# Counting edges of a node pair: 8 columns for its first tile, the next pair's first node from one tile, PSUM banks by source block

**Trace summary.** The page is one execution under the profiler, slowest core; times in us unless marked ns, Lnnn a source line. Parts: engine busy times, 40 slices in busy tenths (PEclk is TensorE's granted clock), DMA queues, the critical chain, the costliest instruction groups (busy, mean ns, idle before and its releaser), DMA issues. The chain is left out here.

```text
span 4984.2 us, 77786 instructions
## 1 busy us (share of the span) xinstructions
PE 3333.6 (67%) x23929; PEld 2809.5 (56%) x23929; DVE 1916.7 (38%) x3588; ACT 1336.4 (27%) x1747; POOL 1626.2 (33%) x1634
## 2 busy tenths in 40 slices
PE   0399999999999999467535544545545555445376
PEld 0277777777777777356334544444444445444366
DVE  2866666666666666320611111111111111111400
ACT  0266666666666666200200000000000000000000
POOL 0000000000000000000057777777777777777100
PEclk9999999999999999789655555555555555555598
DMA  6022222222222222388022222222222222222396
GB/s 122 19 83 83 83 83 81 81 83 83 83 83 83 83 83 83 85 348 338 1 73 54 52 54 52 53 54 52 53 52 53 54 54 52 54 52 54 68 386 280
DMA packets 408941, 464.12 MB, mean 93 GB/s; under 512 B 337497, under 2 KB 352246, under 8 KB 389983
## 3 DMA queue, kind: packets, MB, share of 16 engines
q1 hardware_dynamic: 338080, 402.97, 24.5%
q0 software_dynamic: 51968, 53.32, 5.3%
q10 hardware_dynamic: 18560, 3.82, 0.4%
HBM read 351.74 MB, written 108.19 MB: 92 GB/s over the span
## 5 line engine op out<-in xcount | busy, mean ns | idle before, releaser
L570 POOL DMA_INDIRECT rows_space<-h_rows,idx x1624 | 1623.1, 999 | 2902.1 <-DVE idx L581 2407.3
L933 PE MATMUL ps_x<-win,edge_space 96*128 96x64 f32 x3248 | 688.9, 408 | 343.5 <-DVE edge_space L958 315.1
L940 PE MATMUL ps_ab<-rows_space 128*64 128x64 f32 x3248 | 375.4, 315 | 744.9 <-ACT rows_space L977 744.9
L933 PEld LDWEIGHTS ps_x<-win,edge_space 96*128 96x128 f32 x3248 | 668.2, 317 | 363.6 <-issue 286.5
L940 PEld LDWEIGHTS ps_ab<-rows_space 128*64 128x64 f32 x3248 | 354.3, 225 | 766.8 <-ACT rows_space L977 766.8
L1277 PE MATMUL ps_t<-tmp,hot_src 128*128 128x294 f16 x3248 | 694.7, 295 | 14.4 <-DVE tmp L1203 12.6
L1325 PE MATMUL ps_ab<-x,h_one 128*65 128x240 f32 x2842 | 693.3, 368 | 0.0
L977 ACT ACTIVATE rows_space<-rows_space 128x896 f32<-128x896 f32 x116 | 110.1, 949 | 2082.4 <-DVE rows_space L962 2082.4
L962 DVE TENSOR_TENSOR rows_space<-rows_space,ps_x 128x896 f32<-128x896 f32 x116 | 126.1, 1087 | 1210.3 <-DMA rows_space<-h_rows,idx 1210.3
L1387 ACT ACTIVATE x<-ps_x,stat 128x480 f32<-128x480 f32 (+1 forms) x725 | 534.2, 737 | 50.5 <-PE ps_x L1313 38.3
L1203 DVE TENSOR_SCALAR tmp<-tmp,edge_space 128x588 f16<-128x588 f16 x1624 | 507.2, 365 | 77.0 <-PE ps_t L1277 76.8
(11 more groups left out here) (183 smaller groups left out, 2167.5 us busy)
## 6 DMA issues: line engine op xcount, KB each, us to landing
ea<-ea_c SPq DMA_DIRECT2D x117, 448.0 KB, 4.2
arena<-edge_counts SPq DMA_DIRECT2D x30, 1500.0 KB, 11.1
edge_counts<-arena SPq DMA_DIRECT2D x15, 2940.0 KB, 10.2
arena<-edge_counts SPq DMA_DIRECT2D x30, 1440.0 KB, 11.2
edge_space<-edge_counts SPq DMA_DIRECT2D x28, 1500.0 KB, 11.1
edge_counts<-rows_space SPq DMA_DIRECT2D x14, 2940.0 KB, 9.0
edge_space<-edge_counts SPq DMA_DIRECT2D x28, 1440.0 KB, 11.2
drow<-rel_rows SPq DMA_DIRECT2D x116, 224.0 KB, 3.4
```

Source lines behind the costliest of these rows:

```text
L570: pool.indirect_dma_start(g[:, j, t, 0:width], None, table, bass.IndirectOffsetOnAxis(ap=idx[:, j, t:t + 1], axis=0)).then_inc(e[f"rows{j} ...
L933: last = pe.matmul(ps_x[:, t, :], lhs[:, j % 2, t * P:(t + 1) * P], win[:, j % 2, :], start=True, stop=True)
L940: last = pe.matmul(ps_a[0:W, 0:D], onehot[:, j % 2, t, :], weighted[:, t, :], start=(t == 0), stop=(t == G - 1))
```

**Starting point.**

| | us |
|---|---|
| timed, median of 3 | 5004.22 |
| profiled execution, its own time | 4986.01 |
| its span in the trace | 4984.2 |
| PE busy in 1000 to 2000 us | 983.77 |
| DVE busy in the same | 645.89 |
| ACT busy in the same | 642.95 |
| granted TensorE clock in the same, share of 2.4 GHz | 1.00 |

**Task.**

```python
h = jnp.maximum(_layernorm(x, axis=-1), 0.0)
# _L0_gnn_ref(h, src, dst, beta), n = 6250
norm_h = feat / jnp.maximum(nrm, 1e-12)
cos = jnp.sum(norm_h[src] * norm_h[dst], axis=-1)
e = beta[0] * cos
emax = jax.ops.segment_max(e, dst, num_segments=n)
p = jnp.exp(e - emax[dst])
psum = jax.ops.segment_sum(p, dst, num_segments=n)
p = p / jnp.maximum(psum, 1e-38)[dst]
out = jax.ops.segment_sum(feat[src] * p[:, None], dst, num_segments=n)
```

**Change tried.** A third statistic of each pair, the largest destination of its first tile, is stored, loaded and tested twice: the first tile may reach only 8 columns (`PF`), and must hold no edge of the next pair's first node. The first tile's one-hot has 8 columns of destinations instead of 12, and only the second tile is searched for edges of the next pair's first node. The blocks are padded from 49 to 50 (`NB`), and a PSUM bank holds 25 blocks (`BH`) of all 12 columns, no longer all blocks of 6 columns. The second tile's matmuls come first.

```diff
+PF = 8
+NB = NT + 1
+BH = NB // 2
 # at the start
+                link(dve, dve.tensor_reduce(pair_stat[0:C, 2 * CP:3 * CP], pairs[1][:, :, 0:P], AX.X, ALU.max))
...
+                sp.dma_start(tile_max, pair_d[2:3, :]).then_inc(s_pairs, 16)
...
+                test(8, tile_max, first[0:1, :], PF - 1)
+                test(9, tile_max, second[0:1, :], -1)
...
+                link(dve, dve.memset(iota_wide[:, NT * PW:NB * PW], -5000.0))
                 link(dve, dve.tensor_copy(iota16, iota_wide))
+                link(dve, dve.tensor_copy(iota_first.rearrange("p (b w) -> p b w", w=PF),
+                                          iota_wide.rearrange("p (b w) -> p b w", w=PW)[:, :, 0:PF]))
 # VectorE
-                    tile_hots(hot_next[:, v, :, :], key_next16[:, bass.ds(start, G)], 0)
+                    keys = key_next16[:, bass.ds(start, G)].rearrange("p (q s) -> p q s", s=2)
+                    tile_hots(hot_next[:, v, :, :], keys[:, :, 1], 0)
...
-                    for s in range(2):
-                        made = dve.tensor_scalar(hot_dst[:, 2 * (u % CR) + s, :], iota16,
-                                                 key[:, bass.ds(tile + s, 1)], None, ALU.is_equal)
-                    made.then_inc(c_made, 1)
+                    dve.tensor_scalar(hot_second[:, u % CR, :], iota16, key[:, bass.ds(tile + 1, 1)], None,
+                                      ALU.is_equal)
+                    dve.tensor_scalar(hot_first[:, u % CR, :], iota_first, key[:, bass.ds(tile, 1)], None,
+                                      ALU.is_equal).then_inc(c_made, 1)
 # TensorE
-                    for s in range(2):
-                        for b in range(2):
-                            last = pe.matmul(to[:, b, 0:PH * NT], hot_src[:, c, :, 2 * pair + s],
-                                             hot_dst[:, 2 * (u % CR) + s, b * PH * NT:(b + 1) * PH * NT],
-                                             start=(s == 0), stop=(s == 1))
-                        if s == 0:
-
-                            before = (c * CP + pair - 1) % (CU * CP)
-                            for t in range(2 * (before % CP), 2 * (before % CP) + 2):
-                                pe.matmul(to[:, 0, 0:PH * NT:PH], hot_src[:, before // CP, :, t],
-                                          hot_next[:, before // CP, :, t], start=False, stop=False)
+                    before = (c * CP + pair - 1) % (CU * CP)
+                    for b in range(2):
+                        pe.matmul(to[:, b, 0:PW * BH], hot_src[:, c, :, 2 * pair + 1],
+                                  hot_second[:, u % CR, b * PW * BH:(b + 1) * PW * BH], start=True, stop=False)
+
+                    for b in range(2):
+                        pe.matmul(to[:, b, 0:PW * BH:PW], hot_src[:, before // CP, :, 2 * (before % CP) + 1],
+                                  hot_next[:, before // CP, b * BH:(b + 1) * BH, before % CP],
+                                  start=False, stop=False)
+                    for b in range(2):
+                        last = pe.matmul(
+                            to[:, b, 0:PW * BH].rearrange("p (b w) -> p b w", w=PW)[:, :, 0:PF],
+                            hot_src[:, c, :, 2 * pair],
+                            hot_first[:, u % CR, b * PF * BH:(b + 1) * PF * BH], start=False, stop=True)
                     last.then_inc(c_counted, 1)
 # ScalarE
-                        staged[half][:, :, bass.ds(start, PW)].rearrange("p b (h w) -> p h b w", h=2),
-                        pair_banks[u % PR][:, :, 0:PH * NT].rearrange("p h (b w) -> p h b w", w=PH),
+                        staged[half][:, :, bass.ds(start, PW)].rearrange("p (h b) w -> p h b w", h=2),
+                        pair_banks[u % PR][:, :, 0:PW * BH].rearrange("p h (b w) -> p h b w", w=PW),
                         ACT.Copy).then_inc(c_copied, 1)
```

More of the change, by code:

```diff
@@ L39 @@
 PW = 12
-PH = PW // 2
+PF = 8
+NB = NT + 1
+BH = NB // 2
 CR = 4
@@ L46 @@
 SROW = NT * SW
+STAGE = NB * SW
 LOAD_PARTS = ((0, 25), (25, NT))
@@ L87, in gnn_layers @@
         rel_rows = dram("rel_rows", (C, EC), I16)
-        pair_d = dram("pair_d", (2, PAIRS))
+        pair_d = dram("pair_d", (3, PAIRS))
         edge_counts = dram("edge_counts", (SC, P, SROW), F16)
@@ L108, in gnn_layers @@
         base_scf = sb("base_scf", [1, SC])
-        tests = sb("tests", [1, 12])
+        tests = sb("tests", [1, 16])
         col = sb("col", [P, 8, NT])
@@ L127, in gnn_layers @@
         stat = sb("stat", [P, 8])
-        pair_stat = sb("pair_stat", [P, 2 * CP])
+        pair_stat = sb("pair_stat", [P, 3 * CP])
         passes = sb("passes", [1, 2], I32)
@@ L155, in gnn_layers @@
         pair_min, pair_max = h_flat[:, 0:PAIRS + 2], h_flat[0:1, PAIRS + 2:2 * PAIRS + 2]
+        tile_max = h_flat[0:1, 2 * PAIRS + 2:3 * PAIRS + 2]
         quotient, dst, place = (arena[:, i * T:(i + 1) * T] for i in range(3))
-        iota_wide, offset_f = arena[:, 3 * T:3 * T + PW * NT], arena[0:1, 3 * T + 600:3 * T + 600 + PAIRS]
+        iota_wide, offset_f = arena[:, 3 * T:3 * T + PW * NB], arena[0:1, 3 * T + 600:3 * T + 600 + PAIRS]
         pad_t = PAIRS + 2 * CP
@@ L166, in gnn_layers @@
         free += P * G // 2
-        next_space = edge_space[:, free:free + CU * NT * G // 2]
-        hot_next = next_space.bitcast(F16).rearrange("p (s n g) -> p s n g", s=CU, g=G)
-        free += CU * NT * G // 2
+        next_space = edge_space[:, free:free + CU * NB * CP // 2]
+        hot_next = next_space.bitcast(F16).rearrange("p (s n q) -> p s n q", s=CU, q=CP)
+        free += CU * NB * CP // 2
         window16 = edge_space[:, free:free + 2 * SW].bitcast(F16).rearrange("p (s o w) -> p s o w", s=2, o=2)
@@ L178, in gnn_layers @@
         one16 = tmp[:, :, :].rearrange("p t f -> p (t f)").bitcast(F16)
-        iota16 = one16[:, 0:PW * NT]
-        hot_dst = one16[:, 600:600 + 2 * CR * PW * NT].rearrange("p (s n) -> p s n", s=2 * CR)
+        iota16, iota_first = one16[:, 0:PW * NB], one16[:, PW * NB:(PW + PF) * NB]
+        hot_dst = one16[:, (PW + PF) * NB:(CR + 1) * (PW + PF) * NB].rearrange("p (s n) -> p s n", s=CR)
+        hot_first, hot_second = hot_dst[:, :, 0:PF * NB], hot_dst[:, :, PF * NB:(PF + PW) * NB]
         staged = [space.bitcast(F16).rearrange("p (b w) -> p b w", w=SW)
-                  for space in (arena[:, 0:SROW // 2], rows_space[:, 0:SROW // 2])]
+                  for space in (arena[:, 0:STAGE // 2], rows_space[:, 0:STAGE // 2])]
         halved = rows_space[:, 0:NT * 3 * D // 2].bitcast(F16).rearrange("p (t f) -> p t f", f=3 * D)
@@ L187, in gnn_layers @@
         grown = [x_flat[:, q * QW:(q + 1) * QW] for q in range(ER)]
-        mixed_out = rows_space[0:D + 1, SROW // 2:SROW // 2 + 2 * SW].rearrange("p (s w) -> p s w", s=2)
+        mixed_out = rows_space[0:D + 1, STAGE // 2:STAGE // 2 + 2 * SW].rearrange("p (s w) -> p s w", s=2)
         mixed = arena[:, 0:NT * (D + 1)].rearrange("p (t f) -> p t f", f=D + 1)
@@ L354, in _ @@
                 sp.wait_ge(s_vec, counts["pairs known"])
-                for i in range(2):
+                for i in range(3):
                     sp.dma_start(pair_d[i:i + 1, :].rearrange("o (c q) -> (o c) q", q=CP),
                                  pair_stat[0:C, i * CP:(i + 1) * CP]).then_inc(s_store, 16)
-                sp.wait_ge(s_store, 64)
-                counts[s_store.name] = 64
+                sp.wait_ge(s_store, 80)
+                counts[s_store.name] = 80
                 sp.dma_start(pair_min[:, 0:PAIRS], pair_d[0:1, :].to_broadcast([P, PAIRS])).then_inc(s_pairs, 16)
                 sp.dma_start(pair_max, pair_d[1:2, :]).then_inc(s_pairs, 16)
-                sp.wait_ge(s_pairs, 32)
+                sp.dma_start(tile_max, pair_d[2:3, :]).then_inc(s_pairs, 16)
+                sp.wait_ge(s_pairs, 48)
         half = -(-NT // 2) + 3
@@ L999, in _ @@
             def _(pool):
-                pool.iota(iota_wide, pattern=[[PH * NT, 2], [1, NT], [NT, PH]], base=0, channel_multiplier=0,
+                pool.iota(iota_wide, pattern=[[1, NB], [NT, PW]], base=0, channel_multiplier=0,
                           allow_small_or_imprecise_dtypes=True).then_inc(s_pool, 1)
@@ L1043, in _ @@
                 link(dve, dve.tensor_scalar(tests[:, 7:8], stat[0:1, 7:8], -1.0, -MOST_BETA, ALU.mult, ALU.add))
-                link(dve, dve.tensor_reduce(tests[:, 8:9], tests[:, 0:8], AX.X, ALU.max))
-                link(dve, dve.tensor_scalar(tests[:, 8:9], tests[:, 8:9], 0.0, None, ALU.is_le))
-                link(dve, dve.tensor_copy(dense[:, :], tests[:, 8:9]))
+                link(dve, dve.tensor_reduce(tests[:, 10:11], tests[:, 0:10], AX.X, ALU.max))
+                link(dve, dve.tensor_scalar(tests[:, 10:11], tests[:, 10:11], 0.0, None, ALU.is_le))
+                link(dve, dve.tensor_copy(dense[:, :], tests[:, 10:11]))
                 link(dve, dve.tensor_scalar(offset_f, offset_f, 0.0, float(SW - PW), ALU.max, ALU.min))
@@ L1139, in _ @@
             def _(dve):
```

(12 more changed lines are left out.)

**Effect.** New time over old: 0.9767, so faster.

The changed kernel takes 4889.1 us (median of 4 runs, 4877.14 to 4905.02), the kernel before 5006.43 in the same comparison (4 runs). The ratio is 0.9767, with a 95% interval of 0.9734 to 0.98: about 117 us faster. 4953 us was predicted, in a range from 4930 to 4980: the direction was right, the gain more than twice as large as forecast.

A forecast was written before the change was run, and what follows sets the result against it. TensorE was taken to bound the kernel while edges are counted: 5004 - 61 (812 pairs, 0.075 us less each) + 6 at the start gave 4949 us, put at 4953 for some gain lost to load pitch; range 4930 to 4980.

The forecast's parts named there:

- the reading of the two 49-column matmuls: Next-node count matmuls on TensorE: 0.085 us each, set by weight loads; 25 columns instead of 49 gain nothing, 0.17 us stays.
- the 0.085 to 0.09 of the prediction's sum: Pitch of weight loads beside TensorE's count matmuls, some 0.09 us, taken as the least time of a short matmul.
- the prediction's 0.705 us a pair: TensorE time for a pair's six count matmuls after the change, 0.11 at the end included; 0.075 us less than before.
- The second tile's 300 columns: Second tile's two count matmuls on TensorE, going by columns: twice 0.128, 0.255 us.
- The first tile's 200 columns: First tile's two count matmuls: 0.085 us each by columns, about equal to the load pitch; 0.17 us instead of 0.25.
- The added work at the start: Start's serial VectorE chain: two more tests, a reduction of about 1 us and small copies, about 6 us added.
- the forecast of no new wait: Counting stage: VectorE, ScalarE and transfers have slack, so their changes do not count directly and no new wait on them arises.
- The feared case: Four 0.13 us loads cannot overlap behind short matmuls: 0.54 us for 0.34, about 5111 us; slower at all had chance 0.05.

**Why the prediction was right in direction and held half the gain.**

**Main cause.** The change takes 0.14 us out of the 0.78 us of TensorE that a pair's counts cost, in a stage that TensorE fills; the counting stage of 812 pairs went from 1831.0 to 1726.5 us. The gain has two halves. One is the first tile's narrower one-hot: with 12 columns put back for 8 in the changed kernel, the stage took 57.4 us more. The other is the search for the next pair's first node in one tile instead of two, which streams 25 columns twice instead of 49 twice: with that and the rearrangement of order and banks, but 12 columns, the stage was 47.1 us shorter than before. The kernel before with only those columns cut to 25 gained as much, 52.4 us.

**The step that failed** was the reading of the two 49-column matmuls. They took 0.085 us each with a sixth of the columns of their neighbours, and the prediction put that down to their weight loads, whose starts lay about as far apart; so it counted nothing for 25 columns instead of 49, where the two fell from 0.17 to 0.08 us. But the starts of loads beside a full engine only showed here what the engine let through: with the read laid contiguous, the same loads took half the time. The cost was the read: the 49 values lie 28 bytes apart (one in 14 values of 2 bytes), and were streamed at 1.7 ns a column (0.085 us for 49), where contiguous columns take 0.43 (0.125 us for 294). Three runs on the kernel before show it: with 25 columns of 49 and the same loads the two matmuls fell from 0.17 to 0.09 us and the stage by 52.4 us; with all 49 columns but read contiguously, to 0.09 us as well; with the PSUM columns written contiguously instead, nothing changed (0.17 us, stage 1831.1). The Trainium skill's page "SBUF — State Buffer", in the note on cachelines in the section "Door 1: The DMA port swizzle", says that steps which leave a 16-byte line at each access pay a penalty; the 28-byte step agrees, 1.7 against 0.43 ns. The same note of the Trainium skill says that non-contiguous PSUM access slows matmuls significantly; the runs here don't show it for 49 columns written 24 bytes apart, which with a contiguous read took 0.09 us for two, no more than 4 columns did.

The changed kernel's one-hot also has its columns 14 bytes apart, no longer 28, as it holds one tile in two. No run tries that step by itself; 25 columns at 28 bytes already took no longer than 4, so no gain is to be seen that it could have brought.

**The size of the floor.** With 4 columns left, the two still took 0.09 us. A short matmul with its weight load thus costs about 0.045 us here, not the 0.085 to 0.09 of the prediction's sum. With 0.085 us a pair for the next-node matmuls in place of 0.17, the prediction's 0.705 us a pair becomes 0.62, where the trace has 0.64, and its 4953 us would have been 4953 - 812 x 0.085 = 4884. That this lies so near the 4889.1 measured is partly luck: it takes some 126 us out of the stage, which gave 104.5, and the timed gain of 117 us holds some 20 us more than the stage's gain less the 6.9 us lost at the start.

**What held.** The second tile's 300 columns cost 0.26 us where 0.255 was counted. The first tile's 200 columns went by columns, as said: 0.30 us with the wait at the end, where 0.28 was counted. The added work at the start was counted at 6 us, and the first count matmul came 6.9 us later; but with 12 columns put back, and the same additions, it came only 2.8 us later, so the near match says little. VectorE and ScalarE took no part in the gain; against the forecast of no new wait, TensorE waited 4.7 us for VectorE. The feared case, in which four loads of 0.13 us each stand in a row behind the short matmuls, did not come: four loads took 0.39 us, less than before.

**What the sum of rows leaves.** 0.14 us times 812 is 114 us, the stage gained 104.5. TensorE's waits explain most of the rest: from some 6 us behind the stage's start on it waited 26.1 us in all before and 33.2 after, the new part for VectorE's weighing of the scores and without a releaser that the profile shows ("issue"). The rows of after, by who waited for whom (us in total, times, longest):

```profile
PE ps_x L1330 <- issue: 20.4, 13, 2.0
PE ps_x L1330 <- ACT x L1404: 7.7, 13, 1.3
PE ps_ab L1342 <- DVE x L1241: 4.7, 6, 0.9
```

The timed gain, 117 us, is larger than the 89.4 us between the two traces' spans, because the profiled execution before (4986.01 us) was faster than each of the four timed ones (5003.94 at the least), and the one after (4896.68) slower than its median. The layers behind the stage, which were not changed, took 2937.4 us in one trace and 2945.6 in the other, and the changed kernel's own runs spread over 28 us; what moves them was not tried.

**What to carry to other kernels.**

Where a short matmul costs more than its columns, look first at the step between the columns it reads: here a one-hot read one in 14 cost four times as much a column, and halving the columns took 52 us out of the stage, laying them side by side 44. To tell columns from weight loads, stream fewer columns with the same weights; here the starts of loads beside a busy engine didn't tell. Laying data out for one engine can be dear for the one that writes it: the contiguous layout cost VectorE 2.8 us more each time.

**What the runs showed of the hardware.**

- The slow read hardly goes with TensorE's clock. In the first microseconds of the stage the granted clock is 0.50 (1.2 GHz). TensorE's timeline there, before the change:

```profile
216.26 0.37 PE L1284 MATMUL ps_t<-edge_space,hot_src 128*128 128x49 f16 x2
216.45 1.16 PE L1277 MATMUL ps_t<-tmp,hot_src 128*128 128x294 f16 x4
217.41 0.38 PE L1284 MATMUL ps_t<-edge_space,hot_src 128*128 128x49 f16 x2
```

  The two strided ones take 0.19 us there and 0.17 at 2.4 GHz; four contiguous ones of 294 take 0.96 there, and two of them 0.25 at 2.4 GHz. With the 49 columns read contiguously the two took 0.16 us at 1.2 GHz and 0.09 at 2.4, and with 4 columns 0.12 and 0.09, so the 0.19 us is not the floor. Those two runs' rows at a granted clock of 0.50:

```profile
222.15 0.37 PE L1284 MATMUL ps_t<-edge_space,hot_src 128*128 128x49 f16 x2
222.31 1.20 PE L1277 MATMUL ps_t<-tmp,hot_src 128*128 128x294 f16 x4
```

```profile
216.12 0.26 PE L1284 MATMUL ps_t<-edge_space,hot_src 128*128 128x4 f16 x2
216.24 1.17 PE L1277 MATMUL ps_t<-tmp,hot_src 128*128 128x294 f16 x4
```
- A strided write was dear for VectorE: 686 values of 2 bytes took 3321 ns when consecutive ones were written 100 bytes apart, 506 ns when side by side. And 350 of them in rows of 7, with every second key read, took 512 ns in the changed kernel, no less than 686 in rows of 14.
- ScalarE's copy of the counts took 727 to 734 ns for 600 values in runs of 12 (after), 837 to 855 for 588 in runs of 6 (before), from PSUM to the same strided place. That the longer runs made it faster is not shown by a run of its own. It lies off the path here. Groups of the page, before and after:

```profile
L1374 ACT ACTIVATE arena<-ps_t 128x588 f32 x420 | 351.4, 837 | 307.7 <-PE ps_t L1277 296.5
L1374 ACT ACTIVATE rows_space<-ps_t 128x588 f32 x392 | 335.1, 855 | 274.2 <-PE ps_t L1277 269.0
L1391 ACT ACTIVATE arena<-ps_t 128x600 f32 x420 | 305.4, 727 | 271.3 <-PE ps_t L1299 257.0
L1391 ACT ACTIVATE rows_space<-ps_t 128x600 f32 x392 | 287.7, 734 | 238.7 <-PE ps_t L1299 233.5
```
